# Cross-attention with residual and layer norm: P times v taken into the next batch's step, and PSUM banks dealt out anew

## The chip, the cores and the metric

One core of a Trainium2 chip. The metric is the device time of one execution, in microseconds (us). The engines are named as in the profile: PE is TensorE (PEld its weight loads), ACT is ScalarE, DVE is VectorE, POOL is GpSimd, SP is SyncE, which issues the DMAs. Each engine works through its own list of instructions in order; they wait for one another only by semaphores.

## The reference

For each of B = 16 batches, with x[b] of 512 x 512, ctx[b] of 120 x 256, and one layer's weights, all float32:

```
q = x @ Wq + bq ;  k = ctx @ Wk + bk ;  v = ctx @ Wv + bv
w = softmax(q @ k.T / sqrt(512), axis over the 512 queries)
y = w @ v + x
out = (y - mean(y)) * rsqrt(var(y) + 1e-6) * gamma + beta
```

The softmax runs over the queries, so its maximum and sum are taken along a row of the transposed scores (120 keys on partitions, 512 queries along the free dimension).

## The kernel before, in words

**What is computed per batch.** Wq and Wk are folded into one matrix ahead of the loop, so a batch needs: the transpose of x (`turn_x`, line 376, four blocks e = 0..3, each four 128x128 transposes on PE into one of two banks `xT_ps`, copied to SBUF by ACT in `copy_xT`, line 511); the folded context g (`context_g`, line 349, two halves for each pair of batches, into the bank `cg_ps`, copied by ACT in `copy_g`); v (`context_v`, line 365, copied and split into fp16 high and low parts by `copy_v` on DVE, `v_to_high` on ACT, `v_to_low` on DVE); the scores in fp32 (`scores`, line 403, four matmuls, one for each e, into `s_ps`); the softmax (`softmax_bias` on DVE: maximum and bias; `exponential` on ACT; `softmax_scale` on DVE; `probs_to_high` on ACT; `probs_to_low` on DVE, again fp16 high and low); P times v (`product`, line 383, for each of four units j = 0..3 of 128 rows, three fp16 matmuls high-high, high-low, low-high); and then the residual and the layer norm.

**The layer norm.** `residual` (DVE, line 730) reads the product from PSUM, adds x, writes y and its row sum. Units 0 to 2 of a batch: ACT squares them for the variance (`square`), POOL works out the scale and shift (`finish_statistics`, line 974), ACT applies them (`normalise`, line 544), POOL multiplies with gamma and adds beta (`times_gamma`, `plus_beta`). Unit 3 is DVE's: `statistics`, `center` (subtract the mean, times gamma), `rescale` (times the scale, plus beta). In the last two batches the shares differ: batch 14 has one POOL unit, batch 15 two that ACT and POOL finish, and ACT squares all four units of both. SP stores a batch when POOL and DVE are done and loads x[b+4] when batch b's residuals are done.

**The order.** Every engine's list is written out by hand, in steps s = 1 to 15. In step s, PE turns x[s], does P times v of batch s-2 between the turns, one half of g for a later pair, v of batch s-1, and the scores of batch s, with the turning of a later context pair amid them in odd steps. The softmax of batch s-1 runs on ACT and DVE in step s. The residuals of batch s-2 and the norm of batch s-3 run there too. After step 15 come P times v of batches 14 and 15 and what follows from them.

**The eight PSUM banks.** Two `xT_ps`, `cg_ps`, one `s_ps` for the scores, `a_ps` and `b_ps` for the products (and v in `a_ps`), and `gamma_ps` and `beta_ps`, into which ACT copies gamma and beta in step 2 (lines 617 to 622) so that DVE's `center` and `rescale` read them from PSUM (lines 763 and 771).

**Lines that the steps of the prediction touch.** 380 turns, 399 products, 361 g, 372 v, 413 scores, 345 context turns (PE); 513 `copy_xT`, 508 `copy_g`, 518 exponential, 532 `v_to_high`, 540 square, 546 normalise, 551 bound of a context group, read by POOL's reduction over partitions at 942 (ACT); 696 maximum, 710 start of `softmax_scale`, 727 `v_to_low`, 738 residual, 744 statistics, 763 center, 771 rescale, 886 bias of v scaled for three groups, 686 `key_sum`, 691 `key_dot` (DVE); 965, 970, 979 to 997 (POOL).

## Time and profile before

| | us |
|---|---|
| time before, median of 3 runs | 210.53 (209.53 to 211.19) |
| the profiled execution's own time | 210.66 |
| its span, first to last instruction | 208.8 |
| busy: PE, DVE, ACT, POOL | 185.9, 168.7, 161.5, 143.2 |
| mean granted TensorE clock | 0.968 |

The span is what the views of the trace cover; the rest of the execution's time lies around it. By the first turn of each, step 1 starts at 26.60 us, step 2 at 36.47, step 3 at 46.77, step 4 at 59.37, step 8 at 101.65, step 9 at 112.05, step 14 at 164.65 and step 15 at 174.97; the last scores end at 185.34. Busy is the time in which an engine had an instruction in work, so it can hold instructions that wait for nothing and still set no end.

### The profile page before, as it was taken

The page shows a single profiled execution, that of the slowest core. Times are in us where ns is not written, and L with a number is a line of the kernel's source. Part 1 is how long each engine was busy: PE and PEld are TensorE (multiplying, and loading weights), DVE is VectorE, ACT ScalarE, POOL GpSimd, SP SyncE. Part 2 cuts the span into 40 slices and gives each one's busy share as a digit, 9 for nine tenths or more (in the row PEclk, how much of TensorE's full clock was granted, in tenths as well). Part 3 has the DMA queues.
Part 4 walks back from the last instruction along what each step waited for, and adds up shares of the span by engine and source line. Part 5 has one row for each costly group of instructions (what it writes and reads, how often), then busy time and mean ns, then how long its engine had stood idle before and what let it go on. Part 6 is the DMA issues. An engine that isn't in the chain of part 4 may idle for free. (4 is left out here: it accounts for less than half of the span.)

```text
span 208.8 us, 3310 instructions
## 1 busy us (share of the span) xinstructions
PE 185.9 (89%) x1003; PEld 118.4 (57%) x1003; DVE 168.7 (81%) x413; ACT 161.5 (77%) x334; POOL 143.2 (69%) x164
## 2 busy tenths in 40 slices
PE   6999999998999999999999999999999979995000
PEld 5899585754566656666665656565657545532000
DVE  0559998899879897989796979697969696988991
ACT  2636598658989798979797989798979787869720
POOL 1000000355988987898789878987898989899991
PEclk9999999999999999999999999999999999999755
DMA  4999992060227373647464646464555540404096
GB/s 193 305 382 290 231 345 93 3 202 0 86 118 254 148 273 135 232 170 245 160 228 176 235 170 226 177 220 182 213 191 207 196 201 3 201 2 202 0 371 232
DMA packets 9277, 39.14 MB, mean 187 GB/s; under 512 B 812, under 2 KB 2732, under 8 KB 5420
## 3 DMA queue, kind: packets, MB, share of 16 engines
q1 hardware_dynamic: 9260, 38.93, 52.6%
q8 instruction: 8, 0.13, 0.3%
q14 instruction: 9, 0.07, 0.1%
HBM read 22.15 MB, written 16.78 MB: 186 GB/s over the span
## 5 line engine op out<-in xcount | busy, mean ns | idle before, releaser
L965 POOL TENSOR_TENSOR obuf<-obuf,gamma_all 128x512 f32<-128x512 f32 x43 | 54.2, 1276 | 9.0 <-ACT obuf L546 8.9
L413 PE MATMUL s_ps<-xT,gT 128*120 128x512 f32 x128 | 58.6, 593 | 0.3 <-DVE w_row L819 0.3
L970 POOL TENSOR_TENSOR obuf<-obuf,beta_all 128x512 f32<-128x512 f32 (+1 forms) x29 | 52.1, 1798 | 0.1
L513 ACT ACTIVATE xT<-xT_ps 128x512 f32<-128x512 f32 x64 | 34.6, 595 | 9.6 <-PE xT_ps L380 9.2
L380 PEld LDWEIGHTS xT_ps<-ident,xbuf 128*128 128x128 f32 x256 | 29.7, 141 | 12.0 <-issue 8.0
L413 PEld LDWEIGHTS s_ps<-xT,gT 128*120 128x120 f32 x128 | 22.9, 183 | 23.0 <-issue 18.7
L546 ACT ACTIVATE obuf<-obuf,shift,rstd 128x512 f32<-128x512 f32 x43 | 33.5, 817 | 2.2 <-POOL shift L997 2.2
L380 PE MATMUL xT_ps<-ident,xbuf 128*128 128x128 f32 x256 | 33.4, 273 | 0.6 <-ACT xT L513 0.6
L540 ACT ACTIVATE square_junk<-obuf,y_sum 128x512 f32<-128x512 f32 x46 | 32.9, 718 | 0.0
L738 DVE SCALAR_TENSOR_TENSOR obuf<-a_ps,back_y,xbuf 128x512 f32<-128x512 f32 x30 | 22.4, 746 | 3.2 <-PE a_ps L399 3.1
L399 PE MATMUL b_ps<-v_part,prob_part 120*128 120x512 f16 x90 | 24.3, 379 | 0.4 <-DVE obuf L738 0.4
L399 PE MATMUL a_ps<-v_part,prob_part 120*128 120x512 f16 x90 | 24.4, 379 | 0.0
L372 PE MATMUL a_ps<-wv_part,ctxT 128*120 128x512 f16 x90 | 22.1, 381 | 1.4 <-DVE obuf L738 1.4
L738 DVE SCALAR_TENSOR_TENSOR obuf<-b_ps,back_y,xbuf 128x512 f32<-128x512 f32 x30 | 22.3, 745 | 0.0
L361 PE MATMUL cg_ps<-ctxT,qk_part 128*128 128x240 f16 x156 | 18.1, 266 | 0.0
L696 DVE TENSOR_REDUCE s_max<-s_ps 120x1 f32<-120x512 f32 x16 | 11.1, 691 | 8.7 <-PE s_ps L413 8.6
L361 PEld LDWEIGHTS cg_ps<-ctxT,qk_part 128*128 128x128 f16 x156 | 15.2, 98 | 3.5
L993 POOL TENSOR_TENSOR rstd<-var_eps,minus_half 128x4 f32<-128x4 f32 x16 | 16.3, 1021 | 1.3 <-POOL var_eps L979 0.2
L372 PEld LDWEIGHTS a_ps<-wv_part,ctxT 128*120 128x120 f16 x90 | 10.9, 132 | 8.4 <-issue 3.1
L722 DVE SCALAR_TENSOR_TENSOR a_ps<-a_ps,onto_v,bv_scaled 120x512 f32<-120x512 f32 x15 | 11.4, 758 | 4.8 <-PE a_ps L372 4.8
L399 PEld LDWEIGHTS b_ps<-v_part,prob_part 120*128 120x128 f16 x90 | 8.6, 97 | 11.3 <-DVE obuf L738 1.0
L508 ACT ACTIVATE gT<-cg_ps,u_col,back_g 128x240 f32<-128x240 f32 x26 | 12.9, 555 | 1.4 <-PE cg_ps L361 1.4
(147 smaller groups left out, 277.2 us busy)
## 6 DMA issues: line engine op xcount, KB each, us to landing
xbuf<-in_x SPq DMA_DIRECT2D x16, 1024.0 KB, 5.1
out<-obuf SPq DMA_DIRECT2D x14, 1024.0 KB, 4.0
out<-obuf SPq DMA_DIRECT2D x8, 256.0 KB, 3.2
ctx_nat<-in_ctx SPq DMA_DIRECT2D x4, 480.0 KB, 16.1
wq_nat<-in_L_xattn_Wq SPq DMA_DIRECT2D x2, 512.0 KB, 5.4
wk_nat<-in_L_xattn_Wk SPq DMA_DIRECT2D x1, 512.0 KB, 3.9
wv<-in_L_xattn_Wv SPq DMA_DIRECT2D x1, 512.0 KB, 12.7
bk_all<-in_L_xattn_bk SPq DMA_DIRECT2D x1, 256.0 KB, 7.8
```

Of the source, the lines that this page charges most:

```text
L361: mm = pe.matmul(ps[:, i * 2 * M:(i + 1) * 2 * M], qk_part[:, of_w, c, e * P:(e + 1) * P], ctxT[:, pair % 3, of_ctx, c, :], start=(n == 0) ...
L372: mm = pe.matmul(v_bank(b)[0:M, :], ctxT[:, b // 2 % 3, of_ctx, c, at:at + M], wv_part[:, of_w, c, :], start=(n == 0), stop=(n == len(step ...
L380: mm = pe.transpose(xT_ps[e % 2][:, j, :], xbuf[:, b % XRING, j, e * P:(e + 1) * P], ident[:])
L399: mm = pe.matmul(y_bank(b, j), prob_part[:, b % 2, of_p, j * P:(j + 1) * P], v_part[:, b % 2, of_v, :], start=(n == 0), stop=(n == len(PAS ...
L413: mm = pe.matmul(s_ps[0:M, :], gT[:, b // 2 % 2, e, b % 2 * M:(b % 2 + 1) * M], xT[:, e, :], start=(e == 0), stop=(e == EC - 1))
L513: act.activation(xT[:, e, :].rearrange("p (j q) -> p j q", q=P), xT_ps[e % 2][:], ACT.Copy)\
L540: act.activation(junk[:, j], obuf[:, b % ORING, j, :], ACT.Square, scale=-float(E), bias=y_sum[:, b % 2, j:j + 1], accum_out=square_sum[:, ...
L546: act.activation(obuf[:, b % ORING, j, :], obuf[:, b % ORING, j, :], ACT.Identity, bias=shift[:, b % 2, j:j + 1], scale=rstd[:, b % 2, j:j ...
L738: dve.scalar_tensor_tensor(obuf[:, b % ORING, j, :], y_bank(b, j), back_y[:, g:g + 1], xbuf[:, b % XRING, j, :], ALU.mult, ALU.add, accum_ ...
L965: pool.tensor_tensor(obuf[:, b % ORING, j, :], obuf[:, b % ORING, j, :], gamma_all[:], ALU.mult)\
L970: pool.tensor_tensor(obuf[:, b % ORING, first:end, :], obuf[:, b % ORING, first:end, :], beta_all[:].unsqueeze(1).broadcast_to([P, end - f ...
L993: pool.tensor_tensor(rstd[:, k], var_eps[:], minus_half[:], ALU.pow).then_inc(rstd_done, 1)
```

## The change

**PE.** In step s the products of batch s-1, not s-2, are done, all four in a row, between the scores' second and third matmul. v of batch s, not s-1, is done in step s, ahead of the scores. The order in step s is: turns 0 and 1, half of g (in steps 14 and 15: v), turns 2 and 3, v, scores 0 and 1, the context turn in odd steps, four products, scores 2 and 3. Step 1 does v of batches 0 and 1, both halves of g and the products of batch 0. After step 15 only the products of batch 15 are left. **Banks.** The scores have two banks by turns, v has one of its own; the products of a batch go to `a_ps`, `xT_ps[0]`, `xT_ps[1]` and `b_ps` (batch 15: `cg_ps`, `v_ps` and both score banks). DVE's unit 3 stays in its PSUM bank through residual, statistics and center, and `rescale` writes it to SBUF; so do all units but the first of batch 14, and batch 15's. gamma and beta are read from SBUF and the two copies into PSUM go. **ACT, DVE and POOL** follow: squares of batch s-1 and normalise of batch s-2 in step s; on DVE the residuals of batch s-1 are the last of the step's large work; the scaled bias of v is made for one group in each of steps 2, 6 and 10 instead of three groups in step 2; `key_sum` is in steps 4, 8 and 12 instead of 2, 4 and 6.

The diff, cut to its core:

```diff
+        v_ps = bank("v_ps", [P, 512])
+        s_ps = [bank(f"s_ps{i}", [P, 512]) for i in range(2)]
-        gamma_ps = bank("gamma_ps", [P, 512])
-        beta_ps = bank("beta_ps", [P, 512])
...
+        y_first = (a_ps[:], xT_flat[0], xT_flat[1], b_ps[:])
+        y_last = (cg_ps[:], v_ps[:], s_ps[0][:], s_ps[1][:])
         def y_bank(b, j):
+            return y_last[j] if b == B - 1 else y_first[j]
+        def y_home(b, j):
+            return y_bank(b, j) if b == B - 1 or j >= pool_units(b) else obuf[:, b % ORING, j, :]
+        def scores_bank(b):
+            return s_ps[b % 2][0:M, :]
...
             def context_v(b):
                 pe.wait_ge(wv_low, 1)
-                if 0 < b < B - 1:
-                    pe.wait_ge(y_done, RJ * (b - 1) + 3)
+                if b > 0:
+                    pe.wait_ge(v_low, b)
...
             def turn_x(b, e):
                 if b > 0 or e >= 2:
                     pe.wait_ge(xT_copied, EC * b + e - 1)
+                if b >= 2 and e < 2:
+                    pe.wait_ge(y_done, RJ * (b - 2) + 2 + e)
...
             def product(b, j):
                 if j == 0:
+                    pe.wait_ge(prob_high, b + 1)
+                    pe.wait_ge(v_low, b + 1)
+                if b < B - 1:
+                    if j in (1, 2):
+                        pe.wait_ge(xT_copied, EC * (b + 1) + j + 2)
+                    elif j == 3 and b > 0:
+                        pe.wait_ge(dve_out, dve_units_before(b))
+                    elif j == 3:
+                        pe.wait_ge(g_copied, 2 * EC)
+                elif j == 3:
                     pe.wait_ge(prob_low, b + 1)
                 for n, (of_p, of_v) in enumerate(PASSES):
+                    if j == 0 and of_p == LOW:
+                        pe.wait_ge(prob_low, b + 1)
...
             for s in range(1, B):
                 pe.wait_ge(x_in[s % XRING], 16 * (s // XRING + 1))
                 turn_x(s, 0)
                 turn_x(s, 1)
-                if last >= 0:
-                    product(last, 0)
-                    product(last, 1)
+                if s < B - 2:
+                    context_g(s // 2 + 1, s % 2 if s > 1 else 0, cg_ps)
+                else:
+                    context_v(s)
                 turn_x(s, 2)
                 turn_x(s, 3)
-                if last >= 0:
-                    product(last, 2)
-                    product(last, 3)
                 if s == 1:
-                    context_g(1, 0, cg_ps)
+                    context_v(0)
                     context_g(1, 1, b_ps)
                 elif s < B - 2:
-                    context_g(s // 2 + 1, s % 2, cg_ps)
-                if s == B - 1:
                     context_v(s)
-                context_v(s - 1)
-                scores(s, (s + 3) // 2 if s % 2 == 1 and (s + 3) // 2 < PAIRS else None)
+                scores(s, 0, 2)
+                if s % 2 == 1 and (s + 3) // 2 < PAIRS:
+                    pe.wait_ge(ctx_in_sem[(s + 3) // IN_GROUP], 16)
+                    turn_ctx((s + 3) // 2)
+                for j in range(RJ):
+                    product(s - 1, j)
+                if s == 1:
+                    context_v(1)
+                scores(s, 2, EC)
-            for b in (B - 2, B - 1):
-                for j in range(RJ):
-                    product(b, j)
+            for j in range(RJ):
+                product(B - 1, j)
...
   ACT, step s
                 copy_xT(s, 0)
                 copy_xT(s, 1)
                 exponential(s - 1)
+                copy_xT(s, 2)
                 probs_to_high(s - 1)
-                copy_xT(s, 2)
                 copy_xT(s, 3)
...
+                elif s % 2 == 1:
+                    if s < B - 2:
+                        copy_g(s // 2 + 1, 1, cg_ps)
+                    normalise(norm, 0)
+                else:
+                    normalise(norm, 0)
+                    if s < B - 2:
+                        copy_g(s // 2 + 1, 0, cg_ps)
+                if s > 1:
                     v_to_high(s)
...
                     ctx_to_high((s + 3) // 2)
-                if s == 2:
...
-                    act.activation(gamma_ps[:], gamma_all[:], ACT.Copy).then_inc(norm_copied, 1)
-                    act.wait_ge(beta_in, 16)
-                    act.activation(beta_ps[:], beta_all[:], ACT.Copy).then_inc(norm_copied, 1)
+                if norm >= 0:
+                    normalise(norm, 1)
+                    normalise(norm, 2)
+                for j in range(squares(y)):
+                    square(y, j)
...
   DVE, step s
                 softmax_bias(s - 1)
+                statistics(norm)
+                softmax_scale(s - 1)
+                center(norm, RJ - 1, norm + 1)
+                probs_to_low(s - 1)
...
+                copy_v(s)
+                rescale(norm, RJ - 1)
+                v_to_low(s)
                 residual(y, 0)
                 residual(y, 1)
+                if s % 2 == 1 and (s + 3) // 2 < PAIRS:
+                    ctx_to_low((s + 3) // 2)
                 residual(y, 2)
                 residual(y, 3)
                 if s < IN_GROUP:
                     key_dot(s)
+                if s in (2, 6, 10):
+                    g = s // IN_GROUP + 1
+                    dve.tensor_scalar(bv_scaled[:, g], bv_all[:], scale[:, S_V1 + g - 1:S_V1 + g], None, ALU.mult)\
+                        .then_inc(back_v_done, 1)
+                if s in (4, 8, 12):
+                    key_sum(s // IN_GROUP)

             softmax_bias(B - 1)
-            residual(B - 2, 0)
-            center(B - 3, RJ - 1, B - 2)
+            means(B - 2)
+            center(B - 2, 1, centers_before(B - 2) + 1)
             softmax_scale(B - 1)
-            residual(B - 2, 1)
+            center(B - 2, 2, centers_before(B - 2) + 2)
             probs_to_low(B - 1)
-            residual(B - 2, 2)
-            residual(B - 2, 3)
-            rescale(B - 3, RJ - 1)
+            center(B - 2, 3, centers_before(B - 2) + 3)
+            rescale(B - 2, 1)
             for j in range(RJ):
                 residual(B - 1, j)
-            means(B - 2)
-            for j in range(1, RJ):
-                center(B - 2, j, centers_before(B - 2) + j)
-            for j in range(1, RJ):
-                rescale(B - 2, j)
             means(B - 1)
-            for j in range(RJ):
+            rescale(B - 2, 2)
+            for j in range(2):
+                center(B - 1, j, centers_before(B - 1) + j + 1)
+            rescale(B - 2, 3)
+            for j in range(2, RJ):
                 center(B - 1, j, centers_before(B - 1) + j + 1)
```

In the ACT and DVE parts, `y` is s-1 and `norm` is s-2 after the change (s-2 and s-3 before). ACT's end is now: exponential, `probs_to_high`, `normalise(14, 0)`, four squares of batch 15, then its two scaled units. POOL's `key_multiply` of groups 1 to 3 moves from ahead of the loop and step 3 into steps 2, 4 and 6, behind `finish_statistics`.

## Rows read from the trace of the kernel before

**Rows 1.** Windows: length, busy PE, PEld, DVE, ACT, POOL (count), clock, DMA share, GB/s.

```profile
26.60:36.47 9.87, 9.62 (x60) 6.70 (x58) 8.59 (x26) 8.67 (x18) 0.38 (x1) 1.00 0.59 219
...
46.77:59.37 12.60, 11.51 (x59) 6.46 (x58) 10.98 (x26) 11.34 (x25) 9.97 (x10) 1.00 0.23 85
59.37:164.65 105.28, 105.28 (x557) 64.78 (x556) 88.04 (x208) 93.80 (x196) 90.51 (x100) 1.00 0.54 200
164.65:174.97 10.32, 9.25 (x43) 5.17 (x42) 8.23 (x20) 8.11 (x17) 9.05 (x10) 1.00 0.27 108
...
185.34:208.80 23.46, 5.52 (x25) 2.16 (x23) 17.62 (x44) 11.40 (x25) 18.01 (x21) 0.71 0.47 180
```

**Rows 2.** Timeline, PE, second half of step 8 and the start of step 9.

```profile
103.82 1.04 PE L380 MATMUL xT_ps<-ident,xbuf 128*128 128x128 f32 x8
...
104.69 0.81 PE L399 MATMUL a_ps<-v_part,prob_part 120*128 120x512 f16 x3
...
105.99 1.40 PE L361 MATMUL cg_ps<-ctxT,qk_part 128*128 128x240 f16 x12
...
107.31 1.48 PE L372 MATMUL a_ps<-wv_part,ctxT 128*120 128x512 f16 x6
...
108.62 3.60 PE L413 MATMUL s_ps<-xT,gT 128*120 128x512 f32 x8
...
112.05 1.04 PE L380 MATMUL xT_ps<-ident,xbuf 128*128 128x128 f32 x8
```

**Rows 3.** Groups by line: count, busy us, mean ns, idle before.

```profile
L686 DVE TENSOR_REDUCE c_key<-key_product 120x4 f32<-120x1028 f32 x3 | 3.6, 1214 | 0.0
...
L886 DVE TENSOR_SCALAR bv_scaled<-bv_all,scale 128x512 f32<-128x512 f32 x3 | 3.2, 1121 | 0.0
```

**Rows 4.** Timeline, step 1, ACT and DVE.

```profile
31.43 1.09 ACT L551 ACTIVATE abs_ctx<-ctx_nat 120x1024 f16<-120x1024 f32 x1
...
35.04 0.69 DVE L727 SCALAR_TENSOR_TENSOR v_part<-a_ps,v_part 120x512 f16<-120x512 f32 x1
```

**Rows 5.** Timeline, ACT and DVE in steps 8 and 9.

```profile
105.61 1.07 ACT L513 ACTIVATE xT<-xT_ps 128x512 f32<-128x512 f32 x2
...
106.56 1.52 ACT L546 ACTIVATE obuf<-obuf,shift,rstd 128x512 f32<-128x512 f32 x2
...
107.97 0.99 ACT L508 ACTIVATE gT<-cg_ps,u_col,back_g 128x240 f32<-128x240 f32 x2
...
109.61 0.60 ACT L532 ACTIVATE v_part<-a_ps 120x512 f16<-120x512 f32 x1
...
110.31 0.66 DVE L727 SCALAR_TENSOR_TENSOR v_part<-a_ps,v_part 120x512 f16<-120x512 f32 x1
...
112.25 0.69 DVE L696 TENSOR_REDUCE s_max<-s_ps 120x1 f32<-120x512 f32 x1 [1.29 <-PE s_ps L413]
...
113.66 0.67 ACT L518 ACTIVATE s_ps<-s_ps,s_bias 120x512 f32<-120x512 f32 x1
...
114.48 0.16 DVE L710 RECIPROCAL s_rec<-s_sum 120x1 f32<-120x1 f32 x1
```

**Rows 6.** Timeline, DVE: three instructions in a row, in the tail.

```profile
195.61 2.07 DVE L763 SCALAR_TENSOR_TENSOR xbuf<-obuf,mean,gamma_ps 128x512 f32<-128x512 f32 x3
```

**Rows 7.** Timeline, POOL: the shift of a batch, step 9.

```profile
114.16 0.19 POOL L997 TENSOR_TENSOR shift<-neg_mean,rstd 128x3 f32<-128x3 f32 x1
```

**Rows 8.** Timeline, DVE in step 8: the statistics of unit 3.

```profile
109.49 0.68 DVE L744 BATCH_NORM_STATS2 stats<-obuf 128x6 f32<-128x512 f32 x1
```

**Rows 9.** Timeline, the last DVE instructions.

```profile
202.99 1.41 DVE L771 SCALAR_TENSOR_TENSOR obuf<-xbuf,rstd,beta_ps 128x512 f32<-128x512 f32 x2
```

**Rows 10.** Windows of the tail, columns as in Rows 1.

```profile
188.00:190.00 2.00, 0.14 (x2) 0.05 (x2) 1.88 (x7) 1.89 (x4) 1.87 (x3) 1.00 0.33 135
...
192.00:193.00 1.00, 0.72 (x4) 0.11 (x2) 0.52 (x1) 1.00 (x3) 1.00 (x2) 1.00 0.00 0
...
195.00:196.00 1.00, 0.00 (x0) 0.00 (x0) 0.90 (x7) 1.00 (x3) 0.92 (x3) 0.62 0.00 0
```

More of the change, by code:

```diff
@@ L401, in product, with scores @@
                 mm.then_inc(pv_done, 1)
-            def scores(b, next_pair=None):
-                if b > 0:
-                    pe.wait_ge(prob_low, b)
-                for e in range(EC):
-                    if e == 2 and next_pair is not None:
-                        pe.wait_ge(ctx_in_sem[2 * next_pair // IN_GROUP], 16)
-                        turn_ctx(next_pair)
+            def scores(b, first, end):
+                if first == 0 and b > 1:
+                    pe.wait_ge(prob_low, b - 1)
+                for e in range(first, end):
                     pe.wait_ge(g_copied, EC * (b // 2) + e + 1)
                     pe.wait_ge(xT_copied, EC * b + e + 1)
-                    mm = pe.matmul(s_ps[0:M, :], gT[:, b // 2 % 2, e, b % 2 * M:(b % 2 + 1) * M], xT[:, e, :],
+                    mm = pe.matmul(scores_bank(b), gT[:, b // 2 % 2, e, b % 2 * M:(b % 2 + 1) * M], xT[:, e, :],
                                    start=(e == 0), stop=(e == EC - 1))
-                mm.then_inc(scores_done, 1)
+                if end == EC:
+                    mm.then_inc(scores_done, 1)
             pe.wait_ge(ident_set, 2)
-            keep_warm(12, s_ps)
+            keep_warm(12, s_ps[0])
             pe.wait_ge(wk_in, 16)
@@ L442, in _ @@
             for c in range(LC):
-                mm = pe.matmul(s_ps[0:M, c * P:(c + 1) * P], ones[:], w_diag[:, c, :], start=True, stop=True)
+                mm = pe.matmul(s_ps[0][0:M, c * P:(c + 1) * P], ones[:], w_diag[:, c, :], start=True, stop=True)
             mm.then_inc(w_spread, 1)
@@ L454, in _ @@
             pe.wait_ge(w_row_done, 1)
-            scores(0)
+            scores(0, 0, EC)
             for s in range(1, B):
-                last = s - 2
                 pe.wait_ge(x_in[s % XRING], 16 * (s // XRING + 1))
@@ L517, in exponential @@
                 act.wait_ge(bias_done, b + 1)
-                act.activation(s_ps[0:M, :], s_ps[0:M, :], ACT.Exp, bias=s_bias[:], scale=SCALE,
+                act.activation(scores_bank(b), scores_bank(b), ACT.Exp, bias=s_bias[:], scale=SCALE,
                                accum_out=s_sum[:]).then_inc(probs_done, 1)
@@ L867, in _ @@
                 .then_inc(back_v_done, 1)
+            for j in range(RJ):
+                residual(0, j)
+            copy_v(1)
+            v_to_low(1)
             for s in range(2, B):
-                y, norm = s - 2, s - 3
+                y, norm = s - 1, s - 2
                 softmax_bias(s - 1)
+                statistics(norm)
+                softmax_scale(s - 1)
+                center(norm, RJ - 1, norm + 1)
+                probs_to_low(s - 1)
+                if s == IN_GROUP:
+                    dve.wait_ge(back_v_done, 2 + 3 + 1)
+                if s == 2 * IN_GROUP:
+                    dve.wait_ge(back_v_done, 2 + 3 + 2)
+                if s == 3 * IN_GROUP:
+                    dve.wait_ge(back_v_done, 2 + 3 + 3)
+                copy_v(s)
+                rescale(norm, RJ - 1)
+                v_to_low(s)
@@ L884, in _ @@
-                if s == 2:
-                    for g in range(1, GROUPS):
-                        dve.tensor_scalar(bv_scaled[:, g], bv_all[:], scale[:, S_V1 + g - 1:S_V1 + g], None, ALU.mult)\
-                            .then_inc(back_v_done, 1)
-                if s == B - 1:
-                    copy_v(s)
-                copy_v(s - 1)
-                statistics(y)
-                if s == B - 1:
-                    v_to_low(s)
-                v_to_low(s - 1)
-                if s % 2 == 1 and (s + 3) // 2 < PAIRS:
-                    ctx_to_low((s + 3) // 2)
```

119 lines of the change are left out of this document (36 added, 83 removed).

## The prediction

> **What bounds the kernel now.** I read the busy time by window first, cut at the starts of PE's steps. In steps 4 to 13 PE is busy for all 105.28 us of 105.28, at full clock; ACT has 93.80 and DVE 88.04 of them, POOL 90.51 [rows 1]. So in ten of fifteen steps PE sets the time and nobody makes it wait. The timeline of PE gives a step's content by the starts of its pieces: two turns 0.87 us (103.82 to 104.69), one product 0.65 (two from 104.69 to 105.99), half of g 1.32, v 1.31, scores 3.43 [rows 2]; an even step is 2 x 0.87 + 4 x 0.65 + 1.32 + 1.31 + 3.43 = 10.40. Five even steps and step 13, which turns no context (10.32), leave (105.28 - 52.0 - 10.3) / 4 = 10.74 for an odd one; the context turn is the rest, about 0.4. PE waits in three other places [rows 1]: step 1 (0.25 idle of 9.87), step 3 (12.60 long for a content of 10.74: 1.86, behind ACT, which has the gamma and beta copies and a wait for v), step 14 (10.32 long for 10.40 - 1.32 = 9.08 of content: 1.24). The last scores end at 185.34. Behind them lie 23.46 us in which PE is busy for 5.52 and DVE for 17.62 [rows 1]: two batches of residual and norm, set by DVE. The span is a PE-bound body and a DVE-bound tail; the chain of waits shows the tail's end only.
>
> **The body.** The change takes no PE work away and adds none. It moves one batch of products (4 x 0.65 = 2.60) from behind the last scores to before them; v of batch 14 only changes its step. So the last scores end at 185.34 + 2.60, less the waits that go, plus new ones. The waits: in step 1 half of g now stands between the turns, so 0.25 goes. In step 3 ACT loses the two copies, and DVE's three bias products (3.2 us, 1.12 each [rows 3]) are one for each fourth step: I let all 1.86 go. In step 14 v has its own bank and waits for no residual: 1.24 goes. If steps 3 and 14 kept half, that would be 1.5 more.
>
> New in step 1: the products of batch 0 need the low half of v. PE reaches them at 26.60 + 1.74 (turns) + 2.64 (g) + 1.31 (v) + 1.72 (two scores) + 0.41 = 34.4; where g runs as before, nearer 34.2. The low half ran at 35.04, for 0.69 [rows 4]. It stands on DVE behind the scales of the later groups, these behind POOL's reduction, this behind ACT's bound that starts at 31.43 [rows 4]; none of them moves forward. So PE waits until 35.8: 1.6 us. Queued behind that wait are all products, v of batch 1 and the second half of the scores; DVE then waits for them. Bounds: 0 if POOL were early, 2.6 if ACT's extra g copy (0.99 [rows 5]) comes in front of the high half and DVE is held.
>
> Body: 185.34 + 2.60 - 0.25 - 1.86 - 1.24 + 1.6 = 186.2.
>
> **Whether a step still runs at PE's pace.** The products of batch s-1 now need the softmax of the same step, and the next turns need the banks in which they land. I follow the circle from the start R of DVE's maximum, which begins 0.20 after PE's step (112.25 against 112.05 [rows 2, 5]). Exponential at R + 1.41, reciprocal at R + 2.23 [rows 5]. ACT then has one xT copy, 0.48 (two from 105.61 to 106.56), the high probabilities, 0.6 as for the high half of v, another copy, a normalise, 0.70 (two from 106.56 to 107.97), two g copies, 0.99: the high half of v starts at R + 5.4, the low half 0.70 later [rows 5]. Then DVE has the low half, 0.66 [rows 5], and four residuals, in a row 0.66 each (three take 2.07, the last of them 0.75 with its end [rows 6]): R + 9.4. In an odd step the context's low half comes on top, 0.7 as for v's: 10.1. PE needs 10.40 and 10.74. POOL's circle: the second normalise ends near 107.3, the shift at 114.35 [rows 5, 7], 7.0 later; after the change the normalise ends at R + 6.7, so the shift is there 3.3 into the next step, wanted at 3.7. It also needs the statistics, now at R + 2.2 of that step, and with POOL's 1.6 behind them it may come at 3.9: 0.2 more. So the circle is 9.6 and 10.1, 1.4 short of PE's pace over a pair of steps. DVE's extras at the end of even steps (`key_sum` 1.21, or a bias product 1.12 [rows 3]) fit in that. The places where PE would feel lateness: the products at 6.1 need the high probabilities at about 3.5 (margin 2.6); the context turn at 6.1 needs the g copies at 4.9 (1.2); turn 1 of the next step needs unit 2's residual (1.5). I take 0 for these waits, with an upper bound of 0.4 a step. SP's loads follow the residuals, earlier by a step than before; stores too: hidden.
>
> Reads and writes that move between SBUF and PSUM. The maximum, from PSUM, takes 0.69 [rows 5]; the statistics, from SBUF, 0.68 [rows 8]: I take 0 for the statistics that now read PSUM, between -0.1 and +0.1 each; center and rescale had one PSUM operand and keep one. On the page "VectorE: DVE Perf Modes" the Trainium skill (section on the TRN2 errata) gives a PSUM source 62 cycles more than an SBUF source, 65 ns as an estimate from that page. By it DVE has 0.9 more over 14 batches, in the cover named above; only DVE's last instructions would show it. The rows just named differ by 0.01 only, though they are two kinds of instruction.
>
> **The tail, from the last scores' end T.** Maximum T + 0.2, exponential 1.6, reciprocal not before 2.45. DVE puts `means` and one center of batch 14 in front, so the reciprocal comes at 2.6 and the high probabilities are done at 3.7, the low ones, behind another center, at 4.4. Then DVE: center to 5.0, rescale (its scale is ready at about 4.2, by POOL's circle) to 5.7. PE does batch 15's products from 3.8; at full clock the units are ready at 4.9, 5.5, 6.2, 6.8. Residuals from 5.7 to 8.4, means to 8.8, six instructions of 0.66 to 12.8, two last rescales to 14.3. ACT and POOL finish units 0 and 1 by 14.3 as well (center 10.2, scale 11.0, two on ACT 12.4, then POOL's two additions). From the last end (202.99 + 1.41 = 204.40 [rows 9]) to 208.80 there are 4.4 us of store: T + 18.7 against T + 23.46 before. This part alone gives 4.8.
>
> The clock. PE has nothing between T and T + 3.8. Before, it was idle for 1.86 of the 2.00 us in front of batch 15's products and the clock stayed at 1.00 (2.4 GHz); behind the last product, which ended at 192.72 (0.72 of busy time from 192.00 on), it is 0.62 on average over 195 to 196 [rows 10], so it fell to 1.2 GHz 2.5 us after PE's end. 3.6 us of idle is more than that: I let it fall. Twelve matmuls then take 0.43 each, twice a third of 0.65 [rows 2], a unit 1.3, the fourth is ready at 9.0 instead of 6.8 and its residual starts at 9.2 instead of 7.7: 1.5 more. Tail 20.2. On "TensorE: Matmul & The Clock Gate" (Part 1) the Trainium skill says that the chip's look at PE's activity runs free of the kernel, so that the same gap may fall differently from run to run; by that the 1.5 is in some executions and not in others.
>
> **Sum.** 186.2 + 20.2 = 206.4 of span, against 208.8. The profiled execution took 210.66, 1.86 more than its span, and stands 0.1 above the median: 208.26, so 208.2.
>
> **The rivals.**
> A. The clock stays, or the wait in step 1 is shorter: 206.7, down to 205.2. For it: the idle is only 1.1 longer than what made the clock fall once. Against: it is longer.
> B. The front gives the gain back. DVE has a `key_dot` and a bias product behind the residuals of step 2, starts the maximum of step 3 late, and the first four steps keep a wait of 1.5 to 2 us as before: 209.9. For it: in steps 1 to 3 DVE and ACT have waits of each other that I could only add up. Against: the margins of 1.2 to 2.6 us above.
> C. Slower: the circle of softmax, v and residuals becomes longer than PE's step. It passes between DVE and ACT some six times, and ACT was busy for 93.80 of 105.28 already [rows 1], so it has 1.1 us a step to lose. It decides from 0.8 us a step above my count; at 1.2 above, PE waits 0.4 in each of 13 steps, at turn 1 or at the products: 208.2 + 5.2 = 213.4. Against: it needs a miss of a tenth of the circle.
> D. The change does nothing: the two copies were hidden, the banks were never waited for in steps 4 to 13, so only the order of the last steps counts. That is half of my own forecast; it cannot hide the shorter tail, which is why it gets no chance of its own.
>
> **Chances.** Forecast 0.40, A 0.25, B 0.20, C 0.15. Within 1% (about what a measurement of this kernel can tell from no change) is 208.4 to 212.6. My own forecast's range, 207.5 to 209.2, straddles 208.4: 0.27 of its 0.40 below. Faster by over 1%: 0.27 + 0.25 = 0.52; within 1%: 0.13 + 0.20 = 0.33; slower: 0.15. The range goes from A's far end to the edge of C: 205.4 to 212.2.
>
> **What would show it.** PE all busy in steps 4 to 13 with 105.3 us between the same turns; the last scores near 186.2; a PE wait of 1.6 at the first product; products of batch 14 before the last scores, only 12 matmuls behind them, 0.43 apart if the clock fell; the last DVE instruction ending 14.3 to 15.8 behind the last scores. Wrong it is if the turns or products in mid-kernel show PE waiting for DVE's residuals, for ACT's xT copies or for the probabilities, or if step 3 keeps its 12 us.

## The result, and the profile after

Over 14 executions of each, the changed kernel takes 208.98 us (median; 208.15 to 209.69) against 209.89 for the kernel before: ratio 0.9964, interval 0.9946 to 0.9981. Ratios here and below leave out the executions that ran in the slow state, 213.13 of the kernel before among them. Forecast was 208.2 against 210.53, a ratio of 0.989. So it is faster by 0.4%, a third of what the forecast gives. The profiled execution took 209.69 us, with a span of 207.8, and stands 0.7 above its median.

The windows of the changed kernel, cut at PE's first turn of steps 1, 3, 4, 5, 11, 15 and at the end of the last scores, answer to [rows 1], with the same columns:

```profile
25.42:39.92 14.50, 13.40 (x78) 8.67 (x77) 12.30 (x36) 11.38 (x25) 0.72 (x3) 1.00 0.59 199
...
50.22:62.19 11.97, 10.90 (x60) 6.73 (x59) 11.17 (x23) 9.20 (x19) 9.06 (x10) 1.00 0.47 175
62.19:72.99 10.80, 10.63 (x56) 6.16 (x54) 9.80 (x21) 8.32 (x18) 8.72 (x10) 1.00 0.31 111
72.99:84.67 11.68, 11.11 (x58) 6.73 (x59) 10.57 (x25) 10.26 (x23) 11.16 (x13) 1.00 0.67 256
137.25:148.97 11.72, 10.90 (x60) 6.73 (x59) 10.93 (x21) 9.32 (x21) 8.80 (x10) 1.00 0.50 179
...
178.63:187.70 9.07, 9.07 (x43) 5.00 (x41) 8.26 (x21) 8.40 (x18) 8.75 (x11) 1.00 0.27 111
187.70:207.80 20.10, 5.47 (x13) 1.55 (x12) 14.22 (x36) 7.82 (x18) 11.80 (x13) 0.57 0.42 159
```

Steps 14 and 15 are 9.07 long and all busy, as forecast, and the tail is 20.1 (forecast 20.2). An undisturbed even step takes 10.30 and an odd one 10.71. Steps 3, 4, 5, 9 and 11 take 1.26, 0.50, 0.97, 0.25 and 1.01 more. The timeline of PE says where steps 3, 5 and 11 wait (and that step 1 waits as forecast, though 1.1 and not 1.6):

```profile
34.32 0.81 PE L395 MATMUL a_ps<-v_part,prob_part 120*128 120x512 f16 x3 [1.10 <-DVE v_part L715]
...
57.44 0.60 PE L339 MATMUL cg_ps<-ident,ctx_nat 120*128 120x120 f32 x4 [1.07 <-ACT gT L503]
...
79.92 0.60 PE L339 MATMUL cg_ps<-ident,ctx_nat 120*128 120x120 f32 x4 [0.52 <-ACT gT L503]
...
144.22 0.60 PE L339 MATMUL cg_ps<-ident,ctx_nat 120*128 120x120 f32 x4 [0.81 <-ACT gT L503]
```

It is the context turn, waiting for ACT's g copies: the tightest margin in the forecast, 1.2 us. Step 4, which has no context turn, loses its 0.50 at two other places:

```profile
68.17 1.07 PE L395 MATMUL a_ps<-v_part,prob_part 120*128 120x512 f16 x3
...
72.99 1.30 PE L376 MATMUL xT_ps<-ident,xbuf 128*128 128x128 f32 x8
```

Its first product takes 1.07 in place of 0.81. The turns behind its last scores begin 0.24 late (72.99, where 71.03, the start of these scores, and 1.72 give 72.75), and take 1.30 in place of 1.04, which step 5 pays. They are placed where the first product needs the low probabilities (DVE, 68.05 to 68.80) and the turns need the banks of two residuals (DVE, ending at 72.84 and 73.51). The rows of step 11, in order of cause, lead back from there:

```profile
136.97 2.36 POOL L961 TENSOR_TENSOR obuf<-obuf,beta_all 128x1024 f32<-128x1024 f32 x1
...
137.04 2.57 DVE L892 TENSOR_SCALAR bv_scaled<-bv_all,scale 128x512 f32<-128x512 f32 x1
139.54 0.68 DVE L684 TENSOR_REDUCE s_max<-s_ps 120x1 f32<-120x512 f32 x1
...
140.82 0.66 ACT L513 ACTIVATE s_ps<-s_ps,s_bias 120x512 f32<-120x512 f32 x1 [1.84 <-DVE s_bias L693]
...
143.08 0.99 ACT L503 ACTIVATE gT<-cg_ps,u_col,back_g 128x240 f32<-128x240 f32 x2
```

The bias product takes 2.57 us. Step 11 begins at 137.25, so the maximum starts 2.29 into it in place of 0.20. The g copies behind it end 6.82 into the step (144.07), and PE's context turn, whose row shows 0.81 of idle time, begins at 6.97. The same instruction alone (line 839), and the groups in question:

```profile
L892 DVE TENSOR_SCALAR bv_scaled<-bv_all,scale 128x512 f32<-128x512 f32 x3 | 5.7, 1913 | 0.0
L679 DVE SCALAR_TENSOR_TENSOR key_junk<-ctx_nat,w_row 120x257 f32<-120x257 f32 x4 | 3.9, 982 | 0.0
L674 DVE TENSOR_REDUCE c_key<-key_product 120x4 f32<-120x1028 f32 x3 | 3.7, 1220 | 0.0
L839 DVE TENSOR_SCALAR bv_scaled<-bv_all,scale 128x512 f32<-128x512 f32 x1 | 0.5, 476 | 0.0
```

0.476 us alone, 1.913 on average in the loop: 2.57 twice, and once, ahead of step 7, only this:

```profile
95.17 0.60 DVE L892 TENSOR_SCALAR bv_scaled<-bv_all,scale 128x512 f32<-128x512 f32 x1
```

Ahead of step 11 POOL's addition ends at 136.97 + 2.36 = 139.33 and DVE's product at 137.04 + 2.57 = 139.61, 0.28 later. The timeline of POOL and DVE shows the same pair ahead of step 3, and ahead of step 4 with `key_dot` (0.43 on average in the group of the kernel before):

```profile
50.00 2.55 POOL L961 TENSOR_TENSOR obuf<-obuf,beta_all 128x1024 f32<-128x1024 f32 x1
...
50.26 2.57 DVE L892 TENSOR_SCALAR bv_scaled<-bv_all,scale 128x512 f32<-128x512 f32 x1
...
62.28 2.36 POOL L961 TENSOR_TENSOR obuf<-obuf,beta_all 128x1024 f32<-128x1024 f32 x1
...
62.43 2.49 DVE L679 SCALAR_TENSOR_TENSOR key_junk<-ctx_nat,w_row 120x257 f32<-120x257 f32 x1
```

POOL ends at 52.55 and 64.64, DVE at 52.83 and 64.92: 0.28 each time. What these two kinds of instruction share is that all they read stands in SBUF; the residuals, `center` and `rescale` read one operand from PSUM and keep their 0.74 to 0.76 everywhere. To read from SBUF alone isn't enough, though: `key_sum`, a reduction from SBUF, started at 159.04, 0.07 behind an addition of POOL's (158.97 to 161.34), and took its usual 1.22, and the `tensor_scalar` of one element a row at 76.03 took its usual 0.21 beside an addition of POOL's (75.61 to 77.97).

The last scores end 162.3 us after the start of step 1, where the forecast has 159.6 (186.2 less 26.60). The 2.7 more are 4.0 of lateness in the five steps, less 0.5 by which step 1 waits less than forecast, less 0.7 by which PE's steps from 3 on are shorter than the forecast took them (10.30 for 10.40, 10.71 for 10.74); 0.1 is left over. The starts of step 1 differ from execution to execution by 2.3 us (24.4 to 26.6 in the profiles here), so from now on I compare the **body**, from the first turn of step 1 to that of step 15, and the **rest**, from there to the end of the span. Before, they are 148.37 and 33.83; after, 153.21 and 29.17. Their sums are 182.20 and 182.38: in these two profiles nothing is gained from step 1 on, and the span is 1.0 shorter because step 1 begins 1.2 sooner.

### The profile page after: what moved, and what is told of

Same layout as the page of the kernel before. It is cut to its first block and busy times, and to the rows that moved or that the text cites. A ratio compares the mean times of both kernels' runs of the same rounds, so it can differ in the third digit from the quotient of the medians.

```text
span 207.8 us, 3329 instructions
## 1 busy us (share of the span) xinstructions
PE 186.8 (90%) x1003; PEld 118.3 (57%) x1003; DVE 173.8 (84%) x413; ACT 161.9 (78%) x332; POOL 143.8 (69%) x164
## 5 line engine op out<-in xcount | busy, mean ns | idle before, releaser
L406 PEld LDWEIGHTS s_ps<-xT,gT 128*120 128x120 f32 x128 | 23.1, 183 | 20.1 <-issue 16.0
L535 ACT ACTIVATE square_junk<-obuf,y_sum 128x512 f32<-128x512 f32 x43 | 30.7, 716 | 2.1 <-DVE obuf L726 1.7
L366 PE MATMUL v_ps<-wv_part,ctxT 128*120 128x512 f16 x96 | 23.3, 379 | 0.0
L395 PE MATMUL xT_ps<-v_part,prob_part 120*128 120x512 f16 x90 | 21.9, 379 | 0.0
L726 DVE SCALAR_TENSOR_TENSOR obuf<-xT_ps,back_y,xbuf 128x512 f32<-128x512 f32 x28 | 20.2, 745 | 0.0
L715 DVE SCALAR_TENSOR_TENSOR v_part<-v_ps,v_part 120x512 f16<-120x512 f32 x16 | 11.1, 691 | 9.5 <-ACT v_part L527 9.4
L513 ACT ACTIVATE s_ps<-s_ps,s_bias 120x512 f32<-120x512 f32 x16 | 10.6, 665 | 9.6 <-DVE s_bias L693 9.5
L366 PEld LDWEIGHTS v_ps<-wv_part,ctxT 128*120 128x120 f16 x96 | 12.4, 133 | 5.5
L704 DVE SCALAR_TENSOR_TENSOR prob_part<-s_ps,s_by,prob_part 120x512 f16<-120x512 f32 x16 | 12.0, 750 | 3.7 <-ACT prob_part L520 3.0
L395 PEld LDWEIGHTS xT_ps<-v_part,prob_part 120*128 120x128 f16 x90 | 8.8, 98 | 10.5
L395 PE MATMUL a_ps<-v_part,prob_part 120*128 120x512 f16 x45 | 12.3, 379 | 1.2 <-DVE v_part L715 1.1
```

The costliest lines, as they stand in the source:

```text
L366: mm = pe.matmul(v_ps[0:M, :], ctxT[:, b // 2 % 3, of_ctx, c, at:at + M], wv_part[:, of_w, c, :], start=(n == 0), stop=(n == len(steps) - 1))
L395: mm = pe.matmul(y_bank(b, j), prob_part[:, b % 2, of_p, j * P:(j + 1) * P], v_part[:, b % 2, of_v, :], start=(n == 0), stop=(n == len(PAS ...
L406: mm = pe.matmul(scores_bank(b), gT[:, b // 2 % 2, e, b % 2 * M:(b % 2 + 1) * M], xT[:, e, :], start=(e == 0), stop=(e == EC - 1))
L535: act.activation(junk[:, j], y_home(b, j), ACT.Square, scale=-float(E), bias=y_sum[:, b % 2, j:j + 1], accum_out=square_sum[:, b % 2, j:j ...
L726: dve.scalar_tensor_tensor(y_home(b, j), y_bank(b, j), back_y[:, g:g + 1], xbuf[:, b % XRING, j, :], ALU.mult, ALU.add, accum_out=y_sum[:, ...
```

## The experiments

My theory after the result: two kinds of DVE instruction whose operands all stand in SBUF (bias product and `key_dot`) are held by POOL's addition, DVE starts the maximum late, and the context turn passes that on; this costs what the forecast lacks. All ratios are to the kernel before in the same series.

| kernel | ratio (interval) | body | rest |
|---|---|---|---|
| before | 1 | 148.37 | 33.83 |
| changed | 0.9964 (0.9946 to 0.9981) | 153.21 | 29.17 |
| 1 early | 0.9824 (0.9786 to 0.9862) | 149.21 | 29.41 |
| 2 early, PSUM stand-ins | 0.9756 (0.9708 to 0.9805) | 149.21 | 28.62 |
| 3 early, SBUF stand-ins | 0.9976 (0.9951 to 1.0) | 153.29 | 28.45 |
| 4 POOL by unit | 0.989 (0.9859 to 0.992) | 150.56 | 29.30 |
| 5 turn behind | 0.988 (0.9848 to 0.9911) | 150.70 | 28.32 |
| 6 warm | 0.993 (0.9903 to 0.9956) | 153.16 | 28.16 |
| 7 early and warm | 0.9777 (0.9742 to 0.9813) | 149.20 | 28.26 |
| 8 before, early | 0.9937 (0.9915 to 0.9959) | 146.92 | 33.79 |

Body and rest are from one profiled execution each. The body repeats to 0.13 us wherever the waits are the same (149.20 to 149.21; 153.16 to 153.29).

**1. The extras made early.** The three bias products go to ACT, the two `key_dot` to DVE's idle time in step 1.

```diff
   ACT, step 1, behind ctx_to_high(2)
+                    for g in range(1, GROUPS):
+                        act.activation(bv_scaled[:, g], bv_all[:], ACT.Copy, scale=scale[:, S_V1 + g - 1:S_V1 + g])\
+                            .then_inc(bv_made, 1)
   DVE, behind residual(0, 3)
+            key_dot(2)
+            key_dot(3)
   DVE, end of step s
-                if s < IN_GROUP:
-                    key_dot(s)
-                if s in (2, 6, 10):
-                    ...
```

> Three bias products leave DVE for ACT's idle time in step 1, and the two key dots of steps 2 and 3 run in step 1, while POOL is idle. Theory P (such an instruction, with two reads from SBUF at once, cannot start on DVE beside a running POOL instruction, and took 2.5 us for 0.4 to 0.5): PE's waits in steps 3, 4, 5 and 11 (1.23, 0.40, 0.94, 0.98 longer than their content) go but for 0.2 to 0.5 of them behind the key sums; last scores 3.0 us after their place in the changed kernel's trace less, time 0.985 of the changed kernel's, 0.981 to 0.984 of the kernel before. Theory C (the circle of softmax, v and residuals is itself too long, and any work there makes PE wait): the work moved is 2.3 us of plain length in four steps, less than 1.2 us of wait goes, ratio to the kernel before 0.990 or more.

Measured: 205.7 us, ratio 0.9824. The body loses 4.00 us, all of the lateness, where 3.0 was expected. The window of 40 to 170 us of the changed kernel, columns as in [rows 1]:

```profile
40.00:170.00 130.00, 127.33 (x673) 78.33 (x672) 115.04 (x257) 113.08 (x233) 112.64 (x120) 1.00 0.49 185
```

The same window of this kernel:

```profile
40.00:170.00 130.00, 130.00 (x695) 81.57 (x694) 111.08 (x258) 116.17 (x240) 115.39 (x126) 1.00 0.49 187
```

PE is busy for 130.00 of 130.00: the steps run at PE's pace, as forecast, once these five instructions are out of the way. `key_sum` (1.22 us) is still at the ends of steps 4, 8 and 12, and the circle covers it. Step 11, which begins at 135.22, shows what the undisturbed margin at the context turn is:

```profile
139.50 1.01 ACT L504 ACTIVATE gT<-cg_ps,u_col,back_g 128x240 f32<-128x240 f32 x2
...
141.20 0.57 PE L340 MATMUL cg_ps<-ident,ctx_nat 120*128 120x120 f32 x4
```

The g copies end 5.29 into the step and the turn begins at 5.98: 0.7 us, not the forecast's 1.2.

**2 and 3. Stand-ins at the old places.** The early kernel, with instructions of the same size put where the extras stood: in one, one operand (for the bias product the only tensor) comes from PSUM; in the other, all from SBUF. The stand-in for the bias product is the same operation; that for `key_dot` is a plain product without its sum. Their results are used by nobody.

```diff
   DVE, end of step s, kernel 2
+                if s in (2, 3, 6, 10):
+                    dve.wait_ge(y_done, RJ * y + RJ)
+                if s in (2, 3):
+                    dve.tensor_tensor(dot_junk[0:M, EC, 0:L + 1], ctx_nat[:, s, :], b_ps[0:M, 0:L + 1], ALU.mult)
+                if s in (2, 6, 10):
+                    dve.tensor_scalar(dot_junk[:, EC + 1], b_ps[:], scale[:, S_V1:S_V1 + 1], None, ALU.mult)
   DVE, end of step s, kernel 3: without the wait; w_row[:] and bv_all[:] in place of the two b_ps
```

> As e1_early, with stand-ins at the old places (steps 2, 3, 6, 10) of the same size but with one operand in PSUM, whose results are not used. Theory P: they take 0.4 to 0.7 us each, whatever POOL does, and the time is that of e1_early within 0.5 us. Theory C: the waits of steps 3, 5 and 11 are back, and the time is that of the changed kernel (0.996 of the kernel before).

> As e1_early, with stand-ins at the old places that read SBUF only, as the moved instructions did; results not used. Both theories: the time of the changed kernel, 0.995 to 0.998 of the kernel before. Theory P adds: each stand-in takes up to 2.6 us and ends about 0.3 behind the end of the POOL instruction that ran when it came up; one that meets no POOL instruction takes 0.4 to 0.5.

Measured: 0.9756 and 0.9976. With PSUM the body stays at 149.21; with SBUF it is 153.29 again, the changed kernel's within 0.1. The groups of the stand-ins, in kernel 2:

```profile
L898 DVE TENSOR_SCALAR dot_junk<-b_ps,scale 128x512 f32<-128x512 f32 x3 | 2.2, 750 | 0.1
...
L896 DVE TENSOR_TENSOR dot_junk<-ctx_nat,b_ps 120x257 f32<-120x257 f32 x2 | 0.8, 424 | 0.1
```

and in kernel 3:

```profile
L896 DVE TENSOR_SCALAR dot_junk<-bv_all,scale 128x512 f32<-128x512 f32 x3 | 5.8, 1921 | 0.0
L894 DVE TENSOR_TENSOR dot_junk<-ctx_nat,w_row 120x257 f32<-120x257 f32 x2 | 3.1, 1552 | 0.0
```

The work added in the same slot is 3.0 and 8.9 us for the same arithmetic. Kernel 2's extra wait, for the last residual ahead of it, can only delay its stand-ins, and they are the short ones. Neither the place nor the queue makes them long, but where the operands stand. Kernel 2 is 1.4 us below kernel 1, where within 0.5 was expected. That isn't the body's doing; the rest is 0.8 shorter in its profile, where the clock rose again during the last products (kernel 6). The intervals overlap, and I don't take that as a gain.

**4. POOL by unit.** If DVE is held until POOL's running instruction ends, a shorter POOL instruction must hold it for less. The addition of beta to two units becomes two additions; DVE's list is untouched.

```diff
   POOL, plus_beta
-                pool.wait_ge(pool_gamma, units_before(b) + end)
-                pool.tensor_tensor(obuf[:, b % ORING, first:end, :], ...
+                for j in range(first, end):
+                    pool.wait_ge(pool_gamma, units_before(b) + j + 1)
+                    done = pool.tensor_tensor(obuf[:, b % ORING, j, :], obuf[:, b % ORING, j, :], beta_all[:], ALU.add)
```

> The changed kernel with POOL's addition of beta to two units at once (2.36 us an instruction) cut into two additions of 1.27 us; nothing is moved on DVE. Theory P (a DVE instruction whose operands both stand in SBUF ends about 0.28 us after the POOL instruction that runs when it starts): the bias products at the ends of steps 2 and 10 and the key_dot of step 3 started 0.1 to 0.3 us after such a POOL instruction, so they end 1.0 to 1.3 us sooner, 1.3 to 1.6 us long in place of 2.5; the waits of steps 3, 5 and 11 (1.23, 0.94, 0.98) go nearly whole and so does the 0.40 of step 4: ratio 0.979 to 0.985. Rival S (the instructions are long for their own sake or for their place in the step): they keep 2.5 us, ratio 0.995 to 0.998.

Measured: 0.989, between the two expectations, with a body of 150.56: 2.65 of the 4.00 are gone. POOL and DVE at the end of step 10 of this kernel:

```profile
135.73 2.69 POOL L962 TENSOR_TENSOR obuf<-obuf,beta_all 128x512 f32<-128x512 f32 x2
...
135.81 1.47 DVE L892 TENSOR_SCALAR bv_scaled<-bv_all,scale 128x512 f32<-128x512 f32 x1
```

The product takes 1.47 in place of 2.57. POOL's first addition ends near 135.73 + 1.27 = 137.00, DVE at 137.28: 0.28 again. The hold is as long as the theory has it, the gain is not: 0.979 to 0.985 was expected. What is left (0.15, 0.37, 0.44 and 0.37 in steps 3, 5, 8 and 9) I did not separate. PE's rows show 0.18 and 0.19 of idle time for g copies in steps 5 and 9 and 0.24 for a residual in step 8; POOL now has 2.69 in place of 2.36 for the same work.

**5. The turn behind.** Here DVE's long instructions stay and the place that feels them moves: PE does the context turn behind products 0 and 1, its copies follow later on ACT and DVE.

```diff
   PE, step s
-                if s % 2 == 1 and (s + 3) // 2 < PAIRS:
-                    ...
-                    turn_ctx((s + 3) // 2)
                 for j in range(RJ):
+                    if j == (2 if s > 1 else 0) and s % 2 == 1 and (s + 3) // 2 < PAIRS:
+                        ...
+                        turn_ctx((s + 3) // 2)
                     product(s - 1, j)
   ACT: ctx_to_high behind normalise(norm, 2); DVE: ctx_to_low behind residual(y, 2) (steps 3, 5, 7, 9, 11)
```

> The changed kernel with the context turn of steps 3, 5, 7, 9 and 11 on PE behind products 0 and 1 in place of ahead of product 0 (its copies on ACT and DVE follow at the ends of their steps); DVE's long instructions stay as they are. Theory M (the lateness cost something only through the context turn's margin of 1.2 us, since the g copies end behind the late exponential, while the products have 2 us and more): steps 3, 5 and 11 lose most of their 1.23, 0.94 and 0.98 us of wait, step 4 keeps its 0.40: ratio 0.981 to 0.987, with the bias products still 2.57 us long. Rival (the whole circle is late, and the product's wait for the low half of the probabilities takes the turn's place): 0.993 to 0.998.

Measured: 0.988 with a body of 150.70. The ratio lies just above the expected 0.981 to 0.987, and the body says why. On the timeline of DVE the bias product ahead of step 11 is as long as ever:

```profile
134.54 2.56 DVE L894 TENSOR_SCALAR bv_scaled<-bv_all,scale 128x512 f32<-128x512 f32 x1
```

and on that of PE these are the waits of step 4, the only ones behind step 1 and ahead of the tail:

```profile
66.61 0.61 PE L395 MATMUL a_ps<-v_part,prob_part 120*128 120x512 f16 x2 [0.34 <-ACT prob_part L520]
67.39 0.39 PE L395 MATMUL a_ps<-v_part,prob_part 120*128 120x512 f16 x1 [0.18 <-DVE prob_part L706]
```

Steps 3, 5, 9 and 11 are over their content by 0.11, 0.26, 0 and 0 us in place of 1.26, 0.97, 0.25 and 1.01. But step 4, which has no context turn, is 11.42 long in place of 10.80: there the products wait for the probabilities, first for the high half, then for the low one. So the margin at the turn decided in four of the five steps. Step 4 is the miss: it was to keep its lateness, and it has 1.12 in place of 0.50, most of it at the products and 0.24 at the turns behind. Both theories hold a part; the turn's is the larger.

**6. Warm.** PE is idle for 3.5 us before batch 15's products. 26 transposes into a free bank fill part of it, to see what the fallen clock costs.

```diff
             for j in range(RJ):
+                (once, ahead of the first product)
+                pe.wait_ge(y_done, RJ * (B - 2) + 1)
+                keep_warm(26, a_ps)
                 product(B - 1, j)
```

> The changed kernel with 26 transposes that nothing reads between the last scores and the products of batch 15, so that PE is not idle for 3.5 us. If the fallen clock costs what the trace shows (units 1.28 apart instead of 0.65): products at 0.65, the residuals of batch 15 one behind the other, the tail 1.4 to 1.6 us shorter, ratio to the kernel before 0.988 to 0.990. If DVE's other work sets the tail anyway: less than 0.4 us.

Measured: 0.993, 0.7 us below the changed kernel where 1.4 to 1.6 was expected; the rest is 28.16 against 29.17 in the profiles, 1.0. The size is half of what was expected, and the two intervals still touch (0.9903 to 0.9956, 0.9946 to 0.9981). Windows of the changed kernel around the products show the clock (the last but two of the columns):

```profile
189.00:190.00 1.00, 0.00 (x0) 0.00 (x0) 0.88 (x7) 0.70 (x2) 1.00 (x1) 1.00 0.00 0
190.00:191.00 1.00, 0.00 (x0) 0.00 (x0) 0.97 (x4) 0.44 (x2) 0.83 (x3) 0.81 0.00 0
191.00:192.00 1.00, 0.61 (x2) 0.13 (x2) 0.96 (x2) 0.33 (x1) 1.00 (x2) 0.50 0.00 0
```

and one of this kernel:

```profile
190.00:191.00 1.00, 0.60 (x2) 0.11 (x2) 0.96 (x3) 0.24 (x1) 1.00 (x2) 1.00 0.00 0
```

A granted clock of 0.50 is 1.2 GHz, 1.00 is 2.4 GHz. The clock fell 0.6 into the window from 190, some 2.9 us after PE's last work (187.70). In the slow products a unit takes 1.28, and DVE's two last residuals of the changed kernel wait for them; the third line is the last residual of this kernel:

```profile
195.45 0.76 DVE L726 SCALAR_TENSOR_TENSOR s_ps<-s_ps,back_y,xbuf 128x512 f32<-128x512 f32 x1 [0.32 <-PE s_ps L395]
...
196.73 0.76 DVE L726 SCALAR_TENSOR_TENSOR s_ps<-s_ps,back_y,xbuf 128x512 f32<-128x512 f32 x1 [0.46 <-PE s_ps L395]
...
194.57 0.76 DVE L728 SCALAR_TENSOR_TENSOR s_ps<-s_ps,back_y,xbuf 128x512 f32<-128x512 f32 x1
```

The last scores end at 187.70 and 186.61, so the last residual starts 9.03 behind them and, at full clock, 7.96: the fallen clock cost 1.07 in this pair of profiles, all of it in these two residuals, since the first residual starts 5.95 behind in both. (The rows' idle times, 0.32 and 0.46, give less, as they count from the modelled end of the row before.) The mean clock over the span was 0.958 or 0.959 in four of the changed kernel's 14 executions and 0.965 to 0.973 in ten; with the transposes it was 0.975 to 0.978 in all. So the low clock seems to have lasted less long in most executions than in the profiled one, which has 0.959. Kernel 2's profile is such a case:

```profile
187.00:188.00 1.00, 0.69 (x3) 0.20 (x4) 0.96 (x3) 0.08 (x1) 0.92 (x2) 0.84 0.00 0
...
191.00:192.00 1.00, 0.80 (x4) 0.13 (x2) 0.88 (x3) 0.71 (x4) 0.87 (x1) 0.95 0.96 393
```

Here the last scores end at 183.45, the clock fell some 4.2 later, when the products had begun, and it was back at 1.00 before they were through. The Trainium skill, "TensorE: Matmul & The Clock Gate" (Part 1), says that the chip's look at PE's activity runs free of the kernel; by that the same gap costs differently from run to run, and these runs agree.

**7. Early and warm.**

> Both repairs of the changed kernel at once: the bias products of groups 1 to 3 on ACT and the two key_dots on DVE in step 1, and 26 transposes ahead of batch 15's products. My theory (the two losses are independent: 3.0 us of waits in steps 2 to 13, and the fallen clock of the tail in some of the runs, 0.7 us in the median): the early kernel's 205.7 less 0.7 = 205.0 us, ratio to the kernel before 0.977 to 0.981, below both kernels. Rival (the warm transposes gained because they delayed the products until DVE was free, which the early kernel has anyway): 0.982 as the early kernel alone.

Measured: 204.6 us, ratio 0.9777, within the expected range: the two losses add up (body 149.20, rest 28.26 against 29.41 of kernel 1, 1.15 less). The timeline of PE has 0.83 of wait before batch 15's products in place of 3.5:

```profile
188.74 0.61 PE L396 MATMUL cg_ps<-v_part,prob_part 120*128 120x512 f16 x2 [0.83 <-ACT prob_part L523]
189.52 0.39 PE L396 MATMUL cg_ps<-v_part,prob_part 120*128 120x512 f16 x1 [0.18 <-DVE prob_part L712]
```

This kernel is 2.2% below the kernel before and 1.9% below the changed one. Its interval overlaps those of kernels 1 and 2, so it isn't shown to be the faster one; what speaks for it is the shorter rest.

**8. The kernel before, early.** The edit of kernel 1 in the kernel before, to see how much of kernel 1's gain belongs to both; its gamma and beta copies on ACT stay.

> The kernel before, with the same early placement as the early kernel: bias products of groups 1 to 3 on ACT in step 1, key_dots 2 and 3 on DVE in step 1. It tells what the change is worth when both orders are free of the extras. Theory: the kernel before loses only the wait of its step 3 (1.86 us, of which the three bias products at the start of step 2 are the cause); ratio 0.990 to 0.994, and the early kernel of the change (0.9824) then stands 0.8 to 1.2% below it, by steps 14 and the tail. Rival (most of what the early placement gave belongs to both kernels, 3 us): ratio 0.983 to 0.987 and the change alone is worth nothing.

Measured: 0.9937, within the expected range. Steps 2 and 3 in its windows:

```profile
36.17:46.66 10.49, 10.47 (x56) 6.30 (x54) 8.74 (x25) 8.55 (x19) 4.33 (x2) 1.00 0.29 102
46.66:57.66 11.00, 10.89 (x59) 6.70 (x58) 9.08 (x22) 9.75 (x21) 9.96 (x10) 1.00 0.26 97
```

Step 3 is 11.00 long in place of 12.60 [rows 1]: 1.60 of its 1.86 us of wait were the doing of the moved extras (three bias products and two `key_dot`) and not that of ACT's two copies, which are still there. Step 2 is 0.19 longer. The early kernel of the change stands at 0.9824 / 0.9937 = 0.989 of this one: without the extras in either, the change brings 1.1% (some 0.4 either way). That this is the forecast's 0.989 again is luck: the forecast counted the 1.86 of step 3 as a gain of the change, while here most of it is gone from both kernels; in its place stand 0.5 less of wait in step 1 and PE steps shorter by 0.7 in all, which the forecast didn't have.

## Why the prediction was off

- **The tail**: 20.1 against 20.2, with the clock fallen as expected and the last DVE instruction ending 15.75 behind the last scores (forecast up to 15.8). That it fits so well is luck. The price put on the clock was too high, 1.5, where the profiles give 1.07 and the medians 0.7 (kernel 6). At full clock kernel 6 has 19.1 behind the last scores (186.61 to 205.7) where the forecast has 18.7, so the other terms were 0.4 short; two errors cancel in the 20.2.
- **Steps 14 and 15**: the 1.24 of step 14 went, as forecast.
- **Step 1**: a wait of 1.10 at the first product, where 1.6 stood, behind `v_to_low` as named.
- **The start**: step 1 began at 25.42 in the profiled execution and at 26.60 before, 1.2 sooner, which no term of the forecast has; that is luck. The sum of span, 206.4 against 207.8, would be off by 2.6 without it.
- **The circle**: it fits in PE's step, as forecast (kernel 1, PE busy for 130.00 of 130.00). Its tightest margin was put too high, 1.2 for 0.7.
- **Step 3**: its old wait went but was put down to ACT's copies in the main; kernel 8 shows that the bias products and `key_dot` were 1.60 of it. The change replaced it by another of 1.26.
- **The step that failed** is the sentence that DVE's extras at the ends of even steps ("`key_sum` 1.21, or a bias product 1.12") fit in the 1.4 of slack, and with it "I take 0 for these waits, with an upper bound of 0.4 a step". `key_sum` fits. A bias product beside POOL's addition takes 2.57, not 1.12. A `key_dot` beside it takes 2.49; the sentence has no price for it at all, and in the kernel before it took 0.43. The steps after them were late by 1.26 (step 3), 0.50, 0.97, 0.25 and 1.01: 4.0 us, three times the bound in the worst step. All of it is recovered by kernel 1.

The statement of margins named the place where it struck most, the context turn. Step 4 shows two of the forecast's own signs of being wrong, products late behind the probabilities and turns behind the residuals. Rival B had the path, `key_dot` and a bias product behind the residuals of step 2 and a late maximum in step 3, but not the hold behind it, and for the first steps only; step 11 has it as well.

Step 5's lateness has a `key_sum` behind the long `key_dot` of the step before. Step 9's 0.25 has no long instruction ahead of it. The rows point to lateness carried over by POOL: in step 7 of the changed kernel ACT's first normalise waits for POOL's shift,

```profile
101.31 0.81 ACT L541 ACTIVATE obuf<-obuf,shift,rstd 128x512 f32<-128x512 f32 x1 [1.06 <-POOL shift L988]
```

where it waits 0.20 in kernel 1. With `key_sum` on top, the maximum of step 9 starts 1.52 into its step, against 0.69 in kernel 1. No run tests this by itself; the 0.25 is gone in kernels 1 and 2.

The sign was there in the rows of before. The group of three bias products has a mean of 1.121 [rows 3], while the same operation on the same shape, for group 0, stands in the same view with this:

```profile
L847 DVE TENSOR_SCALAR bv_scaled<-bv_all,scale 128x512 f32<-128x512 f32 x1 | 0.5, 478 | 0.0
```

The timeline of the kernel before, POOL and DVE in step 2, has POOL at work beside the three, and their line by source gives the shortest, the middle and the longest of them in ns:

```profile
40.01 4.52 POOL L950 TENSOR_TENSOR key_product<-ctx_nat,w_row 120x1028 f32<-120x1028 f32 x2 [6.92 <-issue]
...
42.01 3.20 DVE L886 TENSOR_SCALAR bv_scaled<-bv_all,scale 128x512 f32<-128x512 f32 x3
...
L886 DVE TENSOR_SCALAR bv_scaled<-bv_all,scale x3: 474/482/2407, 42.0 to 44.7; 128x512 f32<-128x512 f32 x3
```

Two took 0.47 and 0.48, one 2.41. POOL ends at 44.53 and DVE at 45.21, 0.68 later: the 0.28 and the last, free product. 1.12 was a mean over one product that was held and two that weren't, and the change moves them to where each can meet an addition of 2.36. In place of 1.12 I should have written: 0.48, or up to 0.28 behind the end of whatever POOL is doing.

Of reading from PSUM: the statistics take 0.688 from PSUM against 0.68 from SBUF [rows 8]. The 65 ns that the forecast worked out from "VectorE: DVE Perf Modes" of the Trainium skill don't show in them.

## What to carry to other kernels

Where DVE and POOL work side by side, price a DVE `tensor_scalar` of a whole tile from SBUF, or an operation on two tiles in SBUF, by the POOL instruction that it can meet, not by its own mean; give one of its operands a place in PSUM, put it where POOL is idle, or give it to ACT. When a group's mean is over twice what the same shape takes alone elsewhere, open the group before you use the mean; in this case the trace of before held the answer. And when a change makes a tight circle, list the margins, then ask which rare instruction (here five in the whole kernel) can use up the smallest one; it may be cheaper to move the instruction that feels the lateness (kernel 5) than the one that causes it.

## What the runs showed of the hardware

A bias product (`tensor_scalar`, 128x512, from SBUF) or `key_dot` (two operands of 120x257 in SBUF) on DVE, started while POOL adds in SBUF, ended 0.28 or 0.29 us after POOL's instruction, in each of five long cases in which both rows were read (the changed kernel's at 52.83, 64.92 and 139.61; one of kernel 3, POOL at 140.44 and DVE at 140.73; one of kernel 5, 63.17 and 63.45), and again when POOL's instruction was halved (1.47 long instead of 2.57). With the operand in PSUM the `tensor_scalar` took 0.75, and a product of two 120x257 operands, one in PSUM, 0.42. Not held, though all in SBUF, were the reduction `key_sum` (1.22 beside POOL's work as elsewhere), the statistics of the kernel before (0.68 to 0.69 in 14 batches, POOL at work beside 13 of them) and a `tensor_scalar` of one element a row (0.21). POOL pays too: the addition at 50.00, for which a `key_dot` had started at 49.73, took 2.55 in place of 2.36. The Trainium skill, "SBUF — State Buffer" (section "Who interferes with whom"), describes it: VectorE and GpSimd share a pair of ports that the first to start holds for its whole instruction, and `tensor_scalar` as well as instructions with two SBUF inputs can ask for it. The rows agree with it, with 0.28 from POOL's end to DVE's. Not expected either was that this `tensor_scalar` is slower from PSUM (0.75) than alone from SBUF (0.48), so a PSUM operand is the safe choice beside POOL and the dear one elsewhere.
